# A conditioned attention and feed-forward block: mask and slopes as extra contraction rows, one key/value projection, other turns and halves, and a new order of all instructions

## The chip, the cores and the metric

The kernel runs on one core of a Trainium2 chip. Its time is the device time of one execution in microseconds, as the median of three runs. A core has a matrix engine (TensorE, PE in the profile, its weight loads PEld), VectorE (DVE), ScalarE (ACT) and GpSimd (POOL); SyncE (SP) only issues transfers. Each engine works through its own instruction queue in order, and they wait for each other on semaphores. Matrix products are written to PSUM, which has eight banks of 512 float32 per partition; the other data lie in SBUF.

## The reference

`x` has 32 batches of 32 positions with 256 features. The first condition replaces the features of each batch by a product with one of 8 small matrices and adds a bias over the time axis; attention with 16 heads of 16 dimensions and 4 shared key/value heads follows, with a causal mask and a slope of each head times the distance; then a second condition (one of 200 matrices) and a gated feed-forward with 1024 hidden features. Both are added to `x`.

```python
def cond(x, subjects, weights, bias):
    return jnp.einsum('bct,bcd->bdt', x, weights[subjects]) + bias[subjects][:, :, None]

def attn(x, Wq, Wkv, Wo, bo):
    q = (x @ Wq).reshape(B, T, 16, 16).transpose(0, 2, 1, 3)
    k, v = jnp.split(x @ Wkv, 2, axis=-1)          # 4 heads each
    scores = jnp.einsum('brgtd,bgsd->brgts', qg, k) / sqrt(16)
    bias = jnp.tril(idx[None, :] - idx[:, None]) * slopes[:, :, None, None]
    attn = softmax(where(causal, scores + bias, -inf))
    return einsum('brgts,bgsd->brgtd', attn, v).reshape(B, T, 256) @ Wo + bo

x = x + attn(cond(x, itok_B_0_7, cond_weights, fside_8xS_0), Wq, Wkv, Wo, bo)
x = x + ffn(cond2(x, itok_B_1_198, cond2_weights), w_gate, w_up, w_down)   # down(silu(gate(x)) * up(x))
```

## The kernel before

The 1024 rows of `x` (batch and position) lie as eight groups of 128 partitions, four batches in each. Two groups make a chunk; there are four chunks, `c` from 0 to 3, and `k` names the group in a chunk. For each chunk TensorE does `y_mm` (first condition, with a block-diagonal weight `w1bd`), `q_mm` and `kv_mm` (projections), `score_mm` (all heads of a batch in one matmul of 128 by 128, with keys and queries spread block-diagonally in `kbd` and `qz`), `turn_v` (transposes v), `pv_mm` (probabilities times values), `wo_mm` (output projection), `z_mm` (second condition, `w2bd`), and then for each of eight hidden tiles `up_mm(i)` (gate and up) and `down_mm(i)`, with `i = 8c + m`.

Products that need float32 accuracy are done in one of two ways. In the first, an instruction has float32 operands and shows as two MATMUL records. In the second, `three_passes`, both operands are split into a rounded half (`_hi`, cast on ScalarE) and what is left (`_lo`, subtracted on VectorE or GpSimd), and three fast matmuls are summed. Chunks 0 and 1 use the first way for the projections, everything in the feed-forward but the last tile's `down_mm` the second. An `up_mm` is 12 such matmuls of 256 columns, a `down_mm` 6.

The softmax of a group goes round the engines: VectorE turns the scores out of the bank and adds the mask and slopes (`row_max`, L590; for chunk 0 two matmuls `bias_scores`, L851, have put them into the bank instead), GpSimd subtracts the maximum (`shift`, L256), ScalarE takes the exponential (`exp`), VectorE sums (`row_sum`), GpSimd normalizes (`norm`, L265), VectorE turns it back (`turn_probs`). A hidden tile goes `tanh` (ScalarE), `gate` (VectorE, two instructions), `round_gated` (ScalarE), `low_gated` (GpSimd, L279). The residual `_lo` of the hidden weights is `low_weights`: tiles 0, 3, 5, 7 on GpSimd (L274), 1, 2, 4, 6 on VectorE (L585). `block_diagonal` (L532) multiplies gathered weights with a mask into `w1bd` and `w2bd`; the gathers are indirect transfers that GpSimd issues (L237).

The order on every engine is written out by hand: for chunks 0 and the ramp of chunk 1 as a list of calls, for the rest as a loop over `c` and `m` with conditions. On TensorE, for instance, the steady part reads

```python
            for i in range(MT, NCH * MT + LAG):
...
                if m == 0 and c + 1 < NCH:
                    score_mm(c + 1, 0, alo_ready, (c - 1) * CG + 1)
...
                if c < NCH:
                    up_mm(i)
...
                down_mm(i - LAG)
```

SP issues the loads in one row: index, `x`, the table of constants, the projection weights, then, after the first gathers have landed, the rest of `x` and the eight tiles of hidden weights.

## Time and profile before

| what | before |
|---|---|
| median of three runs | 137.56 us (137.19 to 137.65) |
| profiled execution, span | 136.1 us |
| TensorE busy | 127.3 us, 94% |
| VectorE, ScalarE, GpSimd busy | 88.3, 61.9, 76.2 us |
| chain that ended last | PE 81%, DVE 9%, DMA 3%, POOL 2% |

Times count from the span's start. Records of TensorE overlap: a matmul's record lasts until its end is modelled, so the time that one costs is read from the distance of starts or from the chain of waits, whose pieces follow each other without overlap. A float32 instruction counts as two in "x8". The granted clock is given as a share of 2.4 GHz; 0.50 is 1.2 GHz.

### The profile page before, as it was taken

Reading aid. Unit: us, or ns where it says so; the run is one execution under the profiler, and the core shown is the slowest. Engines: PE = TensorE matmul, PEld = TensorE weight load, DVE = VectorE, ACT = ScalarE, POOL = GpSimd, SP = SyncE. Lnnn points to the kernel's source line nnn. Section 1 sums busy time; section 2 is a strip of 40 time slices with the busy share of each in tenths; the row PEclk is TensorE's granted clock in tenths of the full one; section 3 lists DMA queues with packets and bytes.
Section 4 is the critical chain, followed back from the end, with each engine's and each line's share of the span. In section 5 each row is a group of like instructions: output and inputs, shape, how many; then the busy total and the mean of one; then the engine's idle time right before and its main releaser. Section 6 shows DMA issues by size and latency. Waiting matters only on the chain.

```text
span 136.1 us, 2487 instructions
## 1 busy us (share of the span) xinstructions
PE 127.3 (94%) x948; PEld 116.5 (86%) x948; DVE 88.3 (65%) x165; ACT 61.9 (45%) x142; POOL 76.2 (56%) x80
## 2 busy tenths in 40 slices
PE   6979999999994699999999999999999998999992
PEld 2346876989983699999999999999999998999990
DVE  1331599775999979758957658399686835344422
ACT  3011677899521565741563359225444522324310
POOL 4876037999924999882386558203936522323320
PEclk9995999999999999999999999999999999999999
DMA  3559991000000000000001100000020000002002
GB/s 85 198 152 317 378 387 67 5 0 10 2 5 0 0 2 0 14 10 0 0 0 38 44 0 12 0 5 0 0 72 10 0 0 0 7 0 77 0 5 77
DMA packets 4604, 6.74 MB, mean 49 GB/s; under 512 B 752, under 2 KB 3312, under 8 KB 4592
## 3 DMA queue, kind: packets, MB, share of 16 engines
q1 hardware_dynamic: 4080, 6.31, 13.6%
q0 software_dynamic: 512, 0.26, 0.9%
q8 instruction: 8, 0.13, 0.4%
q14 instruction: 4, 0.03, 0.1%
HBM read 5.52 MB, written 1.05 MB: 48 GB/s over the span
## 4 chain that ended last, share of the span: by engine, by line
PE 81%; DVE 9%; DMA 3%; POOL 2%; issue 1%; ACT 1%
PE bank_dn L966 15%; PE bank_gu L799 11%; PE bank_gu L801 11%; PE bank_gu L800 11%; PE bank_sp L885 5%; PE bank_sp L863 4%; DVE wf_lo L587 4%; PE bank_yz L791 3%; PE bank_gu L813 3%; PE bank_qo L813 3%; PE bank_kv L876 2%; DMA wc<-in_w_cond,idx 2%; PE bank_sp L854 2%; PE bank_yz L914 2%; PE bank_yz L966 2%; PE bank_qo L799 2%
## 5 line engine op out<-in xcount | busy, mean ns | idle before, releaser
L799 PE MATMUL bank_gu<-z_hi,wf_hi 128*128 128x256 f32 x128 | 37.5, 293 | 0.7 <-DVE z_lo L638 0.7
L801 PE MATMUL bank_gu<-z_hi,wf_lo 128*128 128x256 f32 x128 | 36.2, 283 | 0.0
L800 PE MATMUL bank_gu<-z_lo,wf_hi 128*128 128x256 f32 x128 | 36.1, 282 | 0.0
L281 POOL TENSOR_TENSOR g_lo<-gated,g_hi 128x256 fp32r<-128x256 f32 x31 | 23.9, 779 | 19.1 <-ACT g_hi L449 19.0
L799 PEld LDWEIGHTS bank_gu<-z_hi,wf_hi 128*128 128x128 f32 x128 | 24.4, 191 | 0.9 <-DVE z_lo L638 0.9
L644 DVE SCALAR_TENSOR_TENSOR silu<-th,bank_gu 128x256 f32<-128x256 f32 x32 | 13.2, 414 | 18.1 <-ACT th L445 18.1
L800 PEld LDWEIGHTS bank_gu<-z_lo,wf_hi 128*128 128x128 f32 x128 | 24.5, 191 | 0.0
L801 PEld LDWEIGHTS bank_gu<-z_hi,wf_lo 128*128 128x128 f32 x128 | 24.4, 191 | 0.0
L449 ACT CAST g_hi<-gated 128x256 fp32r<-128x256 f32 x31 | 12.4, 406 | 20.0 <-DVE gated L649 19.9
L262 POOL TENSOR_TENSOR sc<-sc,mx 128x512 f32<-128x512 f32 x8 | 8.5, 1063 | 22.9 <-DVE mx L599 22.9
L238 POOL DMA_INDIRECT wc<-in_w_cond,idx x16 | 16.3, 1020 | 5.3 <-issue 3.5
L445 ACT ACTIVATE th<-bank_gu 128x256 f32<-128x256 f32 x32 | 12.2, 384 | 15.1 <-PE bank_gu L801 14.6
L966 PE MATMUL bank_dn<-wf_hi,g_hi 128*128 128x256 f32 x55 | 16.0, 291 | 3.2 <-POOL g_lo L281 3.2
L966 PE MATMUL bank_dn<-wf_hi,g_lo 128*128 128x256 f32 x55 | 15.6, 283 | 0.0
L966 PE MATMUL bank_dn<-wf_lo,g_hi 128*128 128x256 f32 x55 | 15.5, 283 | 0.0
L649 DVE SCALAR_TENSOR_TENSOR gated<-silu,bank_gu 128x256 f32<-128x256 f32 x32 | 13.5, 421 | 1.1
L966 PEld LDWEIGHTS bank_dn<-wf_hi,g_hi 128*128 128x128 f32 x55 | 10.5, 192 | 3.4 <-POOL g_lo L281 3.4
L271 POOL TENSOR_TENSOR sc<-sc,rs 128x512 f32<-128x512 f32 x8 | 8.5, 1067 | 5.7 <-DVE rs L610 5.6
L966 PEld LDWEIGHTS bank_dn<-wf_lo,g_hi 128*128 128x128 f32 x55 | 10.5, 192 | 0.0
L966 PEld LDWEIGHTS bank_dn<-wf_hi,g_lo 128*128 128x128 f32 x55 | 10.5, 191 | 0.0
L587 DVE TENSOR_TENSOR wf_lo<-wf,wf_hi 128x768 fp32r<-128x768 f32 x4 | 8.5, 2134 | 0.0
L863 PEld LDWEIGHTS bank_sp<-qz,kbd 128*128 128x128 f32 x64 | 7.7, 192 | 0.9 <-issue 0.5
(113 smaller groups left out, 254.9 us busy)
## 6 DMA issues: line engine op xcount, KB each, us to landing
wf<-in_w_ffn SPq DMA_DIRECT2D x8, 384.0 KB, 8.1
out_x<-x SPq DMA_DIRECT2D x3, 256.0 KB, 2.2
x_sb<-in_x SPq DMA_DIRECT2D x2, 256.0 KB, 2.8
wqkv_sb<-in_w_qkv SPq DMA_DIRECT2D x1, 512.0 KB
x_sb<-in_x SPq DMA_DIRECT2D x1, 512.0 KB, 7.8
wc<-in_w_cond,idx POOLq DMA_INDIRECT x16, 5.7
wo_sb<-in_w_o SPq DMA_DIRECT2D x1, 256.0 KB
out_x<-x SPq DMA_DIRECT2D x2, 128.0 KB, 1.8
```

The lines of the kernel that those rows point to most:

```text
L238: pool.indirect_dma_start(dst[:, grp, :], None, table_rows, bass.IndirectOffsetOnAxis(ap=idx[:, col + grp:col + grp + 1], axis=0)).then_in ...
L281: pool.tensor_tensor(g_lo[:, i % GRING, :], gated[:, i % GRING, :], g_hi[:, i % GRING, :].bitcast(F32), ALU.subtract).then_inc(glo_ready, 1)
L445: act.activation(th[:, i % 2, :], bank_gu[i % 2][:, 0:CT], ACT.Tanh, scale=0.5).then_inc(tanh_ready, 1)
L449: act.copy(g_hi[:, i % GRING, :], gated[:, i % GRING, :]).then_inc(ghi_ready, 1)
L587: dve.tensor_tensor(wf_lo[:, m, :], wf[:, m, :], wf_hi[:, m, :].bitcast(F32), ALU.subtract).then_inc(wlo_dve, 1)
L644: dve.scalar_tensor_tensor(out=silu2[:, i % 2, :], in0=th[:, i % 2, :], scalar=1.0, in1=bank_gu[i % 2][:, 0:CT], op0=ALU.add, op1=ALU.mult ...
L649: dve.scalar_tensor_tensor(out=gated[:, i % GRING, :], in0=silu2[:, i % 2, :], scalar=0.5, in1=bank_gu[i % 2][:, CT:2 * CT], op0=ALU.mult, ...
L799: pe.matmul(dst, l_hi, r_hi, start=(n == 0), stop=False)
L800: pe.matmul(dst, l_hi, r_lo, start=False, stop=False)
L801: last = pe.matmul(dst, l_lo, r_hi, start=False, stop=(n == len(lhs) - 1))
L863: last = pe.matmul(bank_sp[k][:, b * P:(b + 1) * P], kbd[:, k * GB + b].rearrange("p g s -> p (g s)"), qz[:, k * GB + b].rearrange("p r j ...
L966: last = pe.matmul(down_bank(c, k), g[:, i % GRING, k * P:(k + 1) * P], w[:, m, 2 * C:3 * C], start=(m == 0 and n == 0 and (k == 0 or c == ...
```

## The change

It does the following.

- **Scores.** `kbd` and `qz` become `kx` and `qx`, with 104 contraction rows instead of 128: 64 rows of keys and queries, 32 rows that carry the mask, 8 that carry slopes and distances. The last 40 are constant and are loaded once by four transfers (two for each of two buffers, `c % 2`). The additions on VectorE and the two `bias_scores` go.
- **k and v.** They come out of one projection of 128 columns instead of two, k in the lower 64 partitions and v in the upper. VectorE turns v (`v_turn`) and ScalarE puts it into place (`v_out`, four copies of 32 partitions); `turn_v` on TensorE and the four scaled copies `v_blocks` go.
- **Value products.** The stationary operand has 64 columns instead of 128. The eight matmuls of a chunk write to one bank, alternately its lower and its upper 64 partitions.
- **First condition.** For chunks 0 and 1 a selection matrix (`select`, VectorE) and a matmul (`sel_mm`) with the whole table of 8 matrices take the place of four gathers.
- **Weights.** All eight `low_weights` are on GpSimd.
- **Buffers.** `x1` and `x_sb` are one; `z_hi` and `z_lo` have room for all chunks; the scores of chunk 1 and some first results use other banks.
- **Order.** Every engine's order is new and written out call by call to the end. The first loads of `x` and of the bias rows are issued by ScalarE; SP issues without a wait.

```diff
+GD = KVH * HD
+KROWS = GD + T + 2 * KVH
...
+def score_rows():
...
+    k_mask = np.broadcast_to((s[:, None] == s)[:, None, :], (T, KVH, T))
+    k_slope = (g[:, None] == g)[:, :, None] * s.astype(np.float32)
...
+    q_mask = np.broadcast_to(np.where(s[:, None] > s, np.float32(MASKED), np.float32(0))[:, None, :], (T, REP, T))
+    q_slope = np.broadcast_to(slopes[r].T[:, :, None], (KVH, REP, T))
+    q_t = -slopes[r].T[:, :, None] * s.astype(np.float32)
...
-        qz = sb("qz", [P, CB, 2, RH, T])
-        kbd = sb("kbd", [P, CB, KVH, T])
+        qx = sb("qx", [P, 2, CB, 2, RH, T])
+        kx = sb("kx", [P, 2, CB, KVH, T])
...
+            def load_rows(par):
+                sp.dma_start(kx[GD:KROWS, par].rearrange("p b g s -> p b (g s)"),
+                             rows[:, 0:1, :].to_broadcast([KROWS - GD, CB, P])).then_inc(ld_rows, 16)
+                sp.dma_start(qx[GD:KROWS, par].rearrange("p b r j t -> p b (r j t)"),
+                             rows[:, 1:2, :].to_broadcast([KROWS - GD, CB, P])).then_inc(ld_rows, 16)
...
+            def v_out(c):
+                act.wait_ge(vt_ready, c + 1)
...
                 for g in range(KVH):
-                    last = act.activation(vbdT[:, :, g, :], kv_bank(c, 1), ACT.Copy, scale=head_mask[:, g:g + 1])
-                last.then_inc(vbdT_ready, 1)
+                    src = GD + T * (g // 2)
+                    last = act.copy(vbd[T * g:T * (g + 1), c % 2, :, g, :], vt[src:src + T, :, g % 2, :])
+                last.then_inc(v_ready, 1)
...
+            def select(c):
+                dve.wait_ge(ld_idx, 16)
+                dve.wait_ge(ld_tab, 16)
+                for kt in range(2):
+                    last = dve.scalar_tensor_tensor(
+                        out=selected[:, c, kt],
...
+            def spread_selected(c):
+                dve.wait_ge(pe_sel, c + 1)
...
+            def v_turn(c):
+                dve.wait_ge(pe_kv, c + 1)
+                if c > 0:
+                    dve.wait_ge(v_ready, c)
+                dve.transpose(vt[GD:P].rearrange("p b h d -> p (b h d)"), bank_kv[GD:P, 0:CT]).then_inc(vt_ready, 1)
...
-                if c > 0:
-                    dve.tensor_tensor(v, v, alibi.unsqueeze(1).to_broadcast([P, GB, P]), ALU.add).then_inc(s_biased, 1)
-                    dve.wait_ge(s_biased, n + 1 - CG)
...
+            def sel_mm(c):
+                pe.wait_ge(sel_ready, c + 1)
+                pe.wait_ge(ld_wtab, 16)
+                for k in range(CG):
+                    for kt in range(2):
+                        last = pe.matmul(SEL_BANK[c][:, k * T:(k + 1) * T],
+                                         selected[:, c, kt, k * GB:(k + 1) * GB, :].rearrange("p b c -> p (b c)"),
+                                         wtab[:, kt, :], start=(kt == 0), stop=(kt == 1))
...
-                for n, done in enumerate((pe_k, pe_v)):
-                    (plain_y if c < PLAIN else project_y)(
-                        c, kv_bank(c, n).rearrange("p b t -> p (b t)"), C + n * P).then_inc(done, 1)
+                (plain_y if c < PLAIN else split_y)(c, bank_kv[:, 0:CT], C).then_inc(pe_kv, 1)
...
-            def pv_mm(c, k):
-                pe.wait_ge(pT_ready, c * CG + k + 1)
+            def pv_mm(c):
+                pe.wait_ge(pT_ready, (c + 1) * CG)
...
                 for b in range(GB):
-                    last = pe.matmul(bank_sp[k][:, b * P:(b + 1) * P], vbd[:, c % 2, k * GB + b, :],
-                                     pT[:, c % 2, k * GB + b, :], start=True, stop=True)
+                    for k in range(CG):
+                        last = pe.matmul(pv_bank(c)[GD * k:GD * (k + 1), b * P:(b + 1) * P],
+                                         vbd[:, c % 2, k * GB + b].rearrange("p g d -> p (g d)"),
+                                         pT[:, c % 2, k * GB + b, :], start=True, stop=True, skip_group_check=True)
...
+            z_mm(3)
+            up_mm(23)
+            down_mm(19)
+            down_mm(20)
+            up_mm(24)
```

What the new order changes is shown at three places, as the lists of instructions on an engine: line, operation, result and operands, size, count.

GpSimd from its first gather on, before. `sc<-sc,mx` is `shift`, `sc<-sc,rs` is `norm`, `x<-x_sb,bo_sb` is `add_bo`.

```order
L238 DMA wc<-in_w_cond,idx 128x32 x8
L262 TENSOR_TENSOR sc<-sc,mx 128x512 x2
L271 TENSOR_TENSOR sc<-sc,rs 128x512 x2
L253 TENSOR_TENSOR x<-x_sb,bo_sb 128x512
L276 TENSOR_TENSOR wf_lo<-wf,wf_hi 128x768
L293 TENSOR_TENSOR wqkv_lo<-wqkv_sb,wqkv_hi 128x1024
L238 DMA wc<-in_w_cond,idx 128x32 x2
L276 TENSOR_TENSOR wf_lo<-wf,wf_hi 128x768
L297 TENSOR_TENSOR wo_lo<-wo_sb,wo_hi 128x512
L289 TENSOR_TENSOR y_lo<-yT,y_hi 128x512
L253 TENSOR_TENSOR x<-x_sb,bo_sb 128x512
L262 TENSOR_TENSOR sc<-sc,mx 128x512 x2
```

The same engine after the change, from the first `norm` on:

```order
L317 TENSOR_TENSOR sc<-sc,rs 128x512 x2
L322 TENSOR_TENSOR wf_lo<-wf,wf_hi 128x768 x2
L309 TENSOR_TENSOR sc<-sc,mx 128x512 x2
L322 TENSOR_TENSOR wf_lo<-wf,wf_hi 128x768 x2
L317 TENSOR_TENSOR sc<-sc,rs 128x512 x2
L301 TENSOR_TENSOR x_sb<-x_sb,bo_sb 128x512
L322 TENSOR_TENSOR wf_lo<-wf,wf_hi 128x768 x2
L335 TENSOR_TENSOR y_lo<-yT,y_hi 128x512
L327 TENSOR_TENSOR g_lo<-gated,g_hi 128x256
L339 TENSOR_TENSOR wqkv_lo<-wqkv_sb,wqkv_hi 128x768
L322 TENSOR_TENSOR wf_lo<-wf,wf_hi 128x768
L327 TENSOR_TENSOR g_lo<-gated,g_hi 128x256 x3
```

Ahead of these stand ten gathers (eight before), then `wo_lo`, the two first `shift` and an `add_bo`; eight weight subtractions stand in this queue where four stood, seven of them in this piece.

TensorE from the first condition to the turn of v, before:

```order
L791 MATMUL bank_yz<-w1bd,x_sb 128x128 x4
L778 MATMUL bank_dn<-side_of,ones 128x256
L854 MATMUL bank_sp<-gated,tab 128x512
L813 MATMUL bank_qo<-yT,wqkv_sb 128x256 x2
L813 MATMUL bank_kv<-yT,wqkv_sb 128x256 x2
L813 MATMUL bank_gu<-yT,wqkv_sb 128x256 x4
L863 MATMUL bank_sp<-qz,kbd 128x128 x4
L854 MATMUL bank_sp<-gated,tab 128x512
L863 MATMUL bank_sp<-qz,kbd 128x128 x4
L876 MATMUL bank_kv<-tab,vbdT 128x128 x4
```

And after the change, to the first scores:

```order
L913 MATMUL bank_gu<-wtab,gated 128x32 x4
L924 MATMUL bank_gu<-side_of,ones 128x256
L924 MATMUL bank_dn<-side_of,ones 128x256
L938 MATMUL bank_yz<-w1bd,x_sb 128x128 x4
L913 MATMUL bank_sp<-wtab,gated 128x32 x4
L957 MATMUL bank_kv<-yT,wqkv_sb 128x256 x2
L957 MATMUL bank_qo<-yT,wqkv_sb 128x256 x2
L957 MATMUL bank_gu<-yT,wqkv_sb 128x256 x2
L938 MATMUL bank_yz<-w1bd,x_sb 128x128 x4
L1012 MATMUL bank_sp<-qx,kx 128x128 x8
```

The two matmuls of 512 columns with the mask (L854) and the turn (L876) are gone, one pair of projection matmuls too; two groups of selection matmuls (L913) are new.

VectorE around the second chunk's sum with the output projection (`x<-bank_qo,x` is `x1_out(1)`), before:

```order
L572 TENSOR_TENSOR a_lo<-bank_sp,a_hi 64x2x128 x4
L644 SCALAR_TENSOR_TENSOR silu<-th,bank_gu 128x256
L649 SCALAR_TENSOR_TENSOR gated<-silu,bank_gu 128x256
L627 TENSOR_TENSOR x<-bank_qo,x 128x512
L644 SCALAR_TENSOR_TENSOR silu<-th,bank_gu 128x256
L649 SCALAR_TENSOR_TENSOR gated<-silu,bank_gu 128x256
L638 TENSOR_TENSOR z_lo<-bank_yz,z_hi 128x512
```

And after:

```order
L704 TENSOR_TENSOR a_lo<-bank_sp,a_hi 64x2x128 x4
L742 TENSOR_TENSOR x_sb<-bank_qo,x_sb 128x512
L650 TENSOR_TENSOR w2bd<-wc,tab 128x256
L683 TENSOR_TENSOR kx<-bank_kv,tab 64x1024
L759 SCALAR_TENSOR_TENSOR silu<-th,bank_gu 128x256
L764 SCALAR_TENSOR_TENSOR gated<-silu,bank_gu 128x256
```

The block diagonal `w2bd` of chunk 1 (`diagonal2(1)`) stood ten instructions earlier, ahead of `turn_probs(1,0)`; now it stands right behind `x1_out(1)`, and `k_out(2)` and `gate(4)` behind it.

## Rows read from the trace of the kernel before

**Rows 1.** The page, chain that ended last, share of the span by engine.

```profile
PE 81%; DVE 9%; DMA 3%; POOL 2%; issue 1%; ACT 1%
```

**Rows 2.** Waits of TensorE: who waited for whom, us in total, times, longest.

```profile
PE bank_dn L966 <- POOL g_lo L281: 3.2, 1, 3.2
...
PE bank_gu L799 <- DVE z_lo L638: 0.7, 1, 0.7
```

**Rows 3.** The chain in order of time: start us, us, engine, result, line, count.

```profile
9.62 1.89 PE bank_sp L854 x2
...
16.97 0.86 PE bank_sp L854 x2
...
20.80 1.05 PE bank_dn L778 x2
...
48.38 0.12 PE bank_gu L800
...
58.77 0.89 PE bank_yz L914 x8
...
80.63 0.89 PE bank_sp L885 x8
...
88.17 1.79 PE bank_sp L863 x16
...
92.11 0.44 PE bank_kv L876 x4
...
132.56 0.45 PE bank_dn L966 x2
```

**Rows 4.** Time line of GpSimd: start us, us, instruction, count, idle before.

```profile
3.03 1.12 POOL L238 DMA_INDIRECT wc<-in_w_cond,idx  x1 [1.34 <-DVE idx L668]
...
12.06 0.94 POOL L238 DMA_INDIRECT wc<-in_w_cond,idx  x1 [0.30 <-issue]
18.53 1.15 POOL L262 TENSOR_TENSOR sc<-sc,mx 128x512 f32<-128x512 f32 x1 [5.52 <-DVE mx L599]
...
21.99 2.24 POOL L271 TENSOR_TENSOR sc<-sc,rs 128x512 f32<-128x512 f32 x2 [0.67 <-DVE rs L610]
...
37.01 1.30 POOL L253 TENSOR_TENSOR x<-x_sb,bo_sb 128x512 f32<-128x512 f32 x1
...
47.80 0.97 POOL L281 TENSOR_TENSOR g_lo<-gated,g_hi 128x256 fp32r<-128x256 f32 x1
```

**Rows 5.** Stretches: busy PE, PEld, DVE, ACT, POOL, granted clock, DMA share, GB/s.

```profile
10.00:10.50 0.50, 0.50 (x2) 0.06 (x1) 0.19 (x1) 0.00 (x0) 0.50 (x1) 0.50 0.88 330
...
42.00:44.00 2.00, 0.31 (x3) 0.10 (x1) 1.93 (x4) 0.63 (x1) 0.66 (x2) 1.00 0.00 0
```

**Rows 6.** Time line of TensorE, first instruction of `up_mm(0)`.

```profile
31.14 0.47 PE L799 MATMUL bank_gu<-z_hi,wf_hi 128*128 128x256 f32 x1
```

**Rows 7.** GpSimd's groups by line and shape: count, busy us, mean ns, idle before.

```profile
L281 POOL TENSOR_TENSOR g_lo<-gated,g_hi 128x256 fp32r<-128x256 f32 x31 | 23.9, 779 | 19.1 <-ACT g_hi L449 19.0
...
L262 POOL TENSOR_TENSOR sc<-sc,mx 128x512 f32<-128x512 f32 x8 | 8.5, 1063 | 22.9 <-DVE mx L599 22.9
L276 POOL TENSOR_TENSOR wf_lo<-wf,wf_hi 128x768 fp32r<-128x768 f32 x4 | 7.4, 1838 | 0.0
...
L297 POOL TENSOR_TENSOR wo_lo<-wo_sb,wo_hi 128x512 fp32r<-128x512 f32 x1 | 1.3, 1315 | 0.0
```

**Rows 8.** Time line of VectorE: start us, us, instruction, count.

```profile
30.96 0.94 DVE L587 TENSOR_TENSOR wf_lo<-wf,wf_hi 128x768 fp32r<-128x768 f32 x1
...
34.17 4.97 DVE L587 TENSOR_TENSOR wf_lo<-wf,wf_hi 128x768 fp32r<-128x768 f32 x1
...
47.82 0.36 DVE L535 TENSOR_TENSOR w2bd<-wc,tab 128x256 f32<-128x256 f32 x1
...
50.19 0.42 DVE L649 SCALAR_TENSOR_TENSOR gated<-silu,bank_gu 128x256 f32<-128x256 f32 x1
50.53 1.22 DVE L581 TENSOR_TENSOR kbd<-bank_kv,tab 128x1024 f32<-128x1024 f32 x1
```

956 lines of the change are left out of this document (556 added, 400 removed).

## The prediction

> **What bounds the kernel now.** I read the chain of waits first: TensorE holds 81% of it, VectorE 9% [rows 1]. Then TensorE's own waits: only two are long, 3.2 us for GpSimd's `g_lo` and 0.7 us for VectorE's `z_lo` [rows 2]. So from the middle of the kernel on, time is the sum of TensorE's instructions, and whatever leaves TensorE there leaves the total. Last I read the time lines of GpSimd and VectorE for the first 60 us, because there TensorE works on small pieces that hang on the softmax of the first two chunks, and in the changed order it may run out of work. The kernel therefore has two parts with different limits: a **ramp** up to the end of `z_mm(1)` at 58.77 + 0.89 = 59.66 us, and a **rest** of 133.01 - 59.66 = 73.35 us (last matmul group 132.56 + 0.45) [rows 3]. Behind the last matmul lie 136.1 - 133.0 = 3.1 us that the change does not touch.
>
> **The change part by part: the rest.** These are sums of chain rows at full clock [rows 3].
> - `turn_v` goes (VectorE turns v): in chunks 2 and 3 that is 4 groups of four at 0.44 = 1.76 us.
> - One k/v projection for two: one half of `kv_mm(3)`, 6 matmuls at 0.12 = 0.72 us.
> - `score_mm(2,0)` is issued earlier, ahead of `up_mm(7)`: half of 1.79 = 0.89 us moves from the rest into the ramp. Nothing is saved; it is counted below in the ramp.
> - `z_mm(3)` is now followed by `up_mm(23)`, `down_mm(19)` and `down_mm(20)` before `up_mm(24)` needs `z_lo`: 1.43 + 2 x 0.72 us of work cover the cast and the subtraction, so the 0.7 us wait goes [rows 2].
> - Value products: the same eight matmuls per chunk with the same 128 columns streamed, but 64 output rows each, alternately into the lower and the upper half of the bank. No row shows such a pair. Nearest is the value product itself, 0.89 per four matmuls [rows 3]: if pairs don't overlap, nothing is gained. If each pair runs at once, two chunks save 2 x 0.89 = 1.78. Switching shapes can cost: `bias_mm(2)`, with 8 rows instead of 128, takes 1.05 for what a full-height matmul of the same 512 columns does in 0.86, so 0.19 each [rows 3]; twice makes 0.4 of loss. With ends of -1.78 and +0.4 I take half the gain, 0.9, since nothing in the trace decides.
>
> The Trainium skill (TensorEngine Tiling (Array Packing), Key Properties) says that tiles of the array execute in parallel, and that changing the tiling mode drains the engine; by it the gain would be nearly whole and the total some 0.9 us lower. No run here shows the first; the 0.19 agrees with the second.
>
> Rest: 73.35 - 0.89 - 1.76 - 0.72 - 0.7 - 0.9 = 68.4 us. VectorE and GpSimd have room: VectorE loses the six additions of the mask and four weight subtractions, and GpSimd has done all weights by then. So I cost their remaining work at nothing; if that cover failed, each microsecond would show as a TensorE wait for `gated` or `g_lo`.
>
> **The ramp.** On TensorE it loses both mask matmuls (1.89 and 0.86), four `turn_v`, the v half of the projections and four warming matmuls; with 3.2 us of waiting that is over 9 us [rows 2, 3]. But this gain counts only as far as GpSimd delivers, and there I walk the new order.
>
> *Start.* The weights of chunks 0 and 1 now come from a selection matmul instead of a gather, so `y_mm(0)` no longer waits as it did until the first pair of gathers had landed. TensorE can begin a microsecond or two earlier. This is not what comes out: GpSimd now issues ten gathers ahead of anything else, where it issued eight. The eight start from 3.03 to 12.06, so 1.29 apart [rows 4]; the ten end at about 15.5, `low_wo` takes 1.31, and the first `shift` begins at 16.8 instead of 18.53 [rows 4, 7]. TensorE's scores are ready earlier than that even if the clock drops as it did before: it was granted 0.50, that is 1.2 GHz, around 10 us, after the gap ahead of `y_mm(0)`, and the first mask matmul took 1.89 instead of 0.86 [rows 3, 5]. One such fall hides behind GpSimd's gathers. The four transfers of score rows, on which all scores wait, end some 2.8 MB after the start of all loading; at the 330 GB/s of the stretch at 10 us [rows 5], from about 2 us on, that is 10.5, and they hide in the same place unless they land after 14 us or so. So a gain of 1.7 us.
>
> *To `up_mm(0)`.* From the first `shift` to the end of the second `norm` the old kernel took 18.53 to 24.2 [rows 4]; by the new one, with `add_bo(0)` now in a pause between them, 16.8 to 22.5. From there to `up_mm(0)` it took 6.9 us, to 31.14 [rows 6]. The new one has the shorter `y_mm(2)` where `q_mm(1)` stood, but ScalarE copies out the values only behind three weight casts and the blocks of v; I take 7.1: `up_mm(0)` at 29.6.
>
> *GpSimd's row.* All eight `low_weights` are on GpSimd now (four were on VectorE). From 22.5 its queue reads: two `low_weights`, two `shift`, two `low_weights`, two `norm`, `add_bo`, two `low_weights`, `y_low`, `low_gated(0)`, `low_qkv` (now 768 columns), `low_weights(6)`, `low_gated(1)` and `(2)`.
> At 1.84 for each 768-column subtraction (8 of them), 1.06 for each of four shifts and norms, 1.30 for the two of 512 columns and 0.78 for three `low_gated` [rows 4, 7], this is 14.7 + 4.2 + 2.6 + 2.3 = 23.8; neighbours overlap by some 0.05 (VectorE's last two rows show 50.19 + 0.42 against a next start at 50.53 [rows 8]), sixteen times 0.8. So 23.0 us, to 45.5. TensorE follows it closely: `up_mm(5)` waits for the sixth weight at about 38, `wo_mm(1)` follows the low half of the values at about 40, `kv_mm(2)` and `q_mm(2)` end at 44.5.
>
> *A wait that the change adds.* `diagonal2(1)` on VectorE stands right behind `x1_out(1)`, at about 42.3, and reads two operands from SBUF while GpSimd's row runs. The rows show what happens then: the weight subtraction that started at 34.17 took 4.97 us, until the `add_bo` that ended GpSimd's row (37.01 + 1.30) was over [rows 4, 8]. I expect the same: it gets in at the first gap of GpSimd, before `low_gated(3)`, which waits for a cast that stands behind `q_out(2)` on ScalarE, so at 45.5. Queued behind it on VectorE are `k_out(2)` (1.22) and `gate(4)` (two instructions of 0.42) [rows 8], and TensorE waits for both: `z_mm(1)` at 45.9, `up_mm(6)` at 45.5 + 0.36 + 1.22 + 0.84 = 47.9. Then `up_mm(6)`, `score_mm(2,0)`, two `down_mm`, `up_mm(7)`: 1.43 + 0.89 + 1.43 + 1.43 = 5.2, so the ramp ends at 53.1.
>
> The Trainium skill (SBUF — State Buffer, Who interferes with whom) states that a VectorE instruction with two SBUF inputs and a GpSimd instruction that reads SBUF contend for a pair of ports, which the one that starts first holds for its whole instruction. By that rule the block would wait for one instruction, not for a row of them. The 4.97 differs: VectorE was passed over at several boundaries. By the rule the block would get in behind `low_weights(6)`, two `low_gated` earlier, and the time would be 124.5; this lies in the first rival.
>
> **Sum.** 53.1 + 68.4 + 3.1 = 124.6 us of span. The profiled execution had 136.1 where the median is 137.56, so 1.4 lie around the span: **126.0 us**. With no overlap of value products 126.9, with the whole of it 125.1, with switching losses 127.3.
>
> **The rivals.**
> - *The block gets in early.* If GpSimd lets VectorE in between two instructions, behind `low_weights(6)` at 45.5 - 2 x 0.78 = 44.0, `up_mm(6)` comes 1.5 us earlier: 124.5. It can be still earlier: at 47.82 a block diagonal took only 0.36, although a `low_gated` started at 47.80: it slipped in and GpSimd took 0.97 where the mean is 0.78 [rows 4, 7, 8]. If `diagonal2(1)` does so at 42.3, `z_mm(1)` follows `q_mm(2)` at 44.5 and `up_mm(6)` at 45.4 comes 2.5 us earlier: 123.5, with overlapping value products 122.6.
> - *GpSimd's row has no gap.* If `low_gated(3)` finds its operand ready, the block waits out `low_weights(7)` too: 0.8 + 1.8 = 2.6 more, and later diagonals may meet the same once more. 128.6 to 131.
> - *The clock falls in the ramp.* TensorE idles for about 3 us before `score_mm(1,0)`, because `q_out(1)` stands behind the softmax of chunk 0 on ScalarE. At 1.2 GHz the 5 to 6 us of small matmuls to `up_mm(0)` take up to twice as long, partly under other waits: 2 to 3 us, 128 to 129. Against it: the wait of 3.2 us at 42 left the clock at 1.00 [rows 5].
> - *It doesn't shorten the ramp at all*: GpSimd and the softmax give the same 59.66. Then only the terms of the rest remain, 1.76 + 0.72 + 0.7 + 0.9 = 4.1: 133.5.
> - *Slower.* GpSimd is the one place where all eight weights stand in a row. If its subtractions stretch as the one on VectorE did (by 4.0 us, from 0.94 for another one), every `up_mm` of chunk 0 waits. The gain is 137.6 - 126.0 = 11.6 us; over eight weights it is gone from 1.45 us each, and at 1.8 each the time is 126.0 + 14.4 = 140.4. Against it: GpSimd's four weights took 1.84 in the mean beside a busy VectorE [rows 7], and VectorE now has only six block diagonals and the start with two such operands.
>
> **How the numbers follow.** Forecast (125 to 127.3) 0.43; early block 0.22; no gap 0.17; clock 0.08; no ramp gain 0.05; slower mechanism 0.05, of which 0.01 within 0.3%. A difference of 0.3% is about what this measurement can tell from none. Faster 0.95, same 0.01, slower 0.04. The range runs from the early block with overlap, less half a microsecond for handovers that I cost too high, to nearly the far end of the no-gap case: 122.0 to 130.5; about 0.06 lies below and 0.13 above.
>
> **What would show it.** GpSimd's first `shift` at 16 to 18 us; `up_mm(0)` at 28 to 31; `diagonal2(1)` above 2 us long, beginning near 42; TensorE's eight value products of a chunk in 0.9 to 1.1 us (overlap) or 1.8 (none); end of `up_mm(7)` near 53; no TensorE wait above 0.5 us after that. Wrong would be a gap-free TensorE from 30 us on (the row of GpSimd is no limit), a granted clock of 0.5 after 14 us, or scores that wait for the transfer of their rows.

## The result

| | before | after |
|---|---|---|
| time, median | 137.61 us (137.19 to 141.74, 4 runs) | 130.06 us (129.05 to 130.92, 4 runs) |
| ratio to before | | 0.946, 95% interval 0.939 to 0.953 |
| profiled execution, span | 136.1 us | 129.1 us |
| TensorE busy | 127.3 us, 94% | 118.2 us, 92% |
| VectorE, ScalarE, GpSimd busy | 88.3, 61.9, 76.2 us | 80.7, 55.4, 76.8 us |

The kernel is 5.4% faster. Executions of one kernel spread over some us, and the ratios leave out those more than 1.5% above its fastest. The forecast was 126.0 us with a range of 122.0 to 130.5; the time lies inside, 4 us above the point and 0.4 below the upper end. In the span the miss is 129.1 - 124.6 = 4.5 us.

The page of after gives the chain that ended last by engine, against [rows 1], and the waits of TensorE, against [rows 2] (engine, result and line, who was waited for, us in total, times, longest):

```profile
PE 78%; DVE 7%; ACT 6%; DMA 3%; issue 2%; SPq 1%
```

```profile
PE bank_gu L913 <- DMA wtab<-in_w_cond: 2.1, 1, 2.1
PE bank_dn L1037 <- ACT gated L489: 1.7, 1, 1.7
PE bank_sp L1012 <- issue: 1.3, 1, 1.3
...
PE bank_gu L945 <- DVE gated L764: 0.8, 1, 0.8
PE bank_sp L1012 <- DVE kx L683: 0.4, 1, 0.4
```

The waits of 3.2 and 0.7 us of [rows 2] are gone. The new ones above 0.3 us all lie in the first 53 us. The chain in order of time (start us, us, what), against [rows 3]:

```profile
13.44 1.88 PE bank_kv L957 x4
15.38 0.45 issue
15.83 0.42 DVE w1bd L642
16.25 1.25 DVE w1bd L650
17.50 1.14 DVE kx L683
18.64 0.14 issue
18.78 2.02 PE bank_sp L1012 x16
...
48.07 2.23 DVE w2bd L650
50.29 1.13 DVE kx L683
...
57.79 0.89 PE bank_sp L1012 x8
...
70.36 1.02 PE bank_sp L1024 x16
71.38 0.91 PE bank_dn L1110 x6
...
125.61 0.45 PE bank_dn L1110 x2
```

The first lines are the start: the k/v projection at a slow pace, then three VectorE steps in a row (w1bd L642 is `spread_selected(1)`, w1bd L650 `diagonal1(2)`, kx `k_out(0)`) before the first scores at 18.78. At 48.07 stands `diagonal2(1)`, at 57.79 the end of the ramp (`up_mm(7)` ends, `score_mm(2,1)` begins), at 70.36 the eight value products of chunk 2 in 1.02 us, where four took 0.89 [rows 3]; the `down_mm` behind them takes 0.91 us, where others take 0.72. GpSimd's time line, against [rows 4] (start us, us, instruction, count, idle before):

```profile
14.88 0.94 POOL L286 DMA_INDIRECT wc<-in_w_cond,idx  x1 [0.30 <-issue]
15.93 1.28 POOL L343 TENSOR_TENSOR wo_lo<-wo_sb,wo_hi 128x512 fp32r<-128x512 f32 x1
21.46 1.05 POOL L309 TENSOR_TENSOR sc<-sc,mx 128x512 f32<-128x512 f32 x1 [4.25 <-DVE mx L714]
...
25.04 2.06 POOL L317 TENSOR_TENSOR sc<-sc,rs 128x512 f32<-128x512 f32 x2
...
48.59 1.42 POOL L327 TENSOR_TENSOR g_lo<-gated,g_hi 128x256 fp32r<-128x256 f32 x2
51.90 0.73 POOL L327 TENSOR_TENSOR g_lo<-gated,g_hi 128x256 fp32r<-128x256 f32 x1 [1.89 <-ACT g_hi L511]
```

Here the prediction's steps can be set against what came:

| step | predicted | after | difference |
|---|---|---|---|
| gathers and `low_wo` done, first `shift` could begin | 16.8 | 17.2 | +0.4 |
| first `shift` | 16.8 | 21.46 | **+4.7** |
| second `norm` ends | 22.5 | 27.10 | +4.6 |
| GpSimd's row from there to its first gap | 23.0 us | 50.01 - 27.10 = 22.9 us | -0.1 |
| first `shift` to the end of the ramp | 36.3 us | 57.79 - 21.46 = 36.3 us | 0.0 |
| rest, to the last matmul | 68.4 us | 126.06 - 57.79 = 68.3 us | -0.1 |
| tail | 3.1 us | 3.0 us | -0.1 |

The whole miss stands in one line. GpSimd was ready at 17.2, as said, and then stood idle for 4.25 us, because VectorE had no row maximum for it. So the question for the experiments is what holds the first scores until 18.78; the other questions are whether the value products overlap, and what `diagonal2(1)` waits for.

### The profile page after: what moved, and what is told of

Read it like the earlier page. It is cut to its first block, busy times and chain, and to the rows that moved or that the text cites. A ratio compares the mean times of both kernels' runs of the same rounds, so it can differ in the third digit from the quotient of the medians.

```text
span 129.1 us, 2377 instructions
## 1 busy us (share of the span) xinstructions
PE 118.2 (92%) x898; PEld 109.6 (85%) x898; DVE 80.7 (62%) x162; ACT 55.4 (43%) x134; POOL 76.8 (59%) x80
## 4 chain that ended last, share of the span: by engine, by line
PE 78%; DVE 7%; ACT 6%; DMA 3%; issue 2%; SPq 1%
PE bank_dn L1110 15%; PE bank_gu L945 12%; PE bank_gu L946 11%; PE bank_gu L947 11%; PE bank_sp L1012 4%; PE bank_yz L938 3%; DMA wtab<-in_w_cond 3%; PE bank_sp L1024 2%; PE bank_kv L957 2%; PE bank_yz L1110 2%; DVE kx L683 2%; PE bank_yz L1057 2%; DVE w2bd L650 2%; ACT wf_hi L423 2%; PE bank_qo L945 2%
## 5 line engine op out<-in xcount | busy, mean ns | idle before, releaser
L327 POOL TENSOR_TENSOR g_lo<-gated,g_hi 128x256 fp32r<-128x256 f32 x31 | 22.5, 739 | 29.0 <-ACT g_hi L511 29.0
L945 PE MATMUL bank_gu<-z_hi,wf_hi 128*128 128x256 f32 x128 | 36.9, 288 | 0.9 <-DVE gated L764 0.8
L946 PE MATMUL bank_gu<-z_lo,wf_hi 128*128 128x256 f32 x128 | 36.2, 283 | 0.0
L947 PE MATMUL bank_gu<-z_hi,wf_lo 128*128 128x256 f32 x128 | 36.2, 283 | 0.0
L507 ACT ACTIVATE th<-bank_gu 128x256 f32<-128x256 f32 x32 | 12.2, 383 | 30.5 <-PE bank_gu L947 30.4
L286 POOL DMA_INDIRECT wc<-in_w_cond,idx x12 | 11.7, 973 | 4.8 <-issue 3.2
L322 POOL TENSOR_TENSOR wf_lo<-wf,wf_hi 128x768 fp32r<-128x768 f32 x8 | 14.5, 1838 | 0.0
L511 ACT CAST g_hi<-gated 128x256 fp32r<-128x256 f32 x31 | 11.8, 403 | 6.3 <-DVE gated L764 6.0
L1110 PEld LDWEIGHTS bank_dn<-wf_hi,g_hi 128*128 128x128 f32 x55 | 10.5, 191 | 0.3 <-DVE x_sb L771 0.2
L1110 PEld LDWEIGHTS bank_dn<-wf_lo,g_hi 128*128 128x128 f32 x55 | 10.5, 192 | 0.0
L1110 PEld LDWEIGHTS bank_dn<-wf_hi,g_lo 128*128 128x128 f32 x55 | 10.5, 191 | 0.0
L1012 PE MATMUL bank_sp<-qx,kx 104*128 104x128 f32 x56 | 7.3, 279 | 1.7 <-issue 1.3
```

The lines of the kernel that those rows point to most:

```text
L286: pool.indirect_dma_start(dst[:, grp, :], None, table_rows, bass.IndirectOffsetOnAxis(ap=idx[:, col + grp:col + grp + 1], axis=0)).then_in ...
L322: pool.tensor_tensor(wf_lo[:, m, :], wf[:, m, :], wf_hi[:, m, :].bitcast(F32), ALU.subtract).then_inc(wlo_ready, 1)
L327: pool.tensor_tensor(g_lo[:, i % GRING, :], gated[:, i % GRING, :], g_hi[:, i % GRING, :].bitcast(F32), ALU.subtract).then_inc(glo_ready, 1)
L507: act.activation(th[:, i % 2, :], bank_gu[i % 2][:, 0:CT], ACT.Tanh, scale=0.5).then_inc(tanh_ready, 1)
L511: act.copy(g_hi[:, i % GRING, :], gated[:, i % GRING, :]).then_inc(ghi_ready, 1)
L945: pe.matmul(dst, l_hi, r_hi, start=(n == 0), stop=False)
```

## Experiments

Each kernel is the changed one with the edit shown. TensorE's granted clock falls at other places in each trace, mostly in the first 36 us and once at 53 us, so traces are compared stage by stage. `first_wo` is the output projection of chunk 0, `a_out(0)` ScalarE's copy of the value products that it reads.

### The changed kernel once more

> The changed kernel once more, beside the three variants, so that they can be compared with it on the same chip. 129 to 131 us. Its marks in the first trace: selection matmul starts at 6.0, GpSimd's first shift at 21.5, ramp ends (second scores of chunk 2) at 57.8 us. If the start is what varies between its runs (129.1 and 130.9), the marks of this trace shift together by up to 2 us and the distance from the first shift to the end stays at 107.6.

131.08 us (128.82 to 132.45), span 130.6. The first `shift` came at 22.52 and the end of the ramp at 59.31, 36.8 us later. In this execution the clock also fell behind TensorE's wait for `a_out(0)` (stretch, then busy PE, PEld, DVE, ACT, POOL, granted clock, DMA share, GB/s):

```profile
32.00:34.00 2.00, 2.00 (x6) 1.62 (x6) 0.62 (x2) 1.96 (x4) 2.00 (x3) 0.58 0.00 0
```

The two `first_wo` took 1.59 and 1.91 us, against 1.13 and 1.03 in the first execution. This is the rival "the clock falls in the ramp", at a place 5 us behind the one named. From the first `shift` to `y_mm(2)` it took 14.4 us, against 12.7 in the first execution: such a fall, where it comes, costs 1.7 us there. At the end of the ramp only 0.5 of it is left (36.8 against 36.3).

### Clock alone: a longer warming block

```diff
-            keep_warm(6)
+            keep_warm(11)
```

> Eleven warming matmuls instead of six, so that TensorE is busy until the table of matrices lands at 5.9 us. Theory: the start is late because its small matmuls run at 1.2 GHz from 6 to 16 us (selection 1.89, bias 2.0, first condition 2.0, k/v 1.88 us where full speed gives 0.9, 1.2, 0.9, 0.9). Then they shrink, the first shift comes 2 to 4 us earlier than 21.5, and the time falls by as much: 126 to 128. Rival: the clock falls again in the gaps, as it did in the old kernel at 9.7 us, and the first shift moves by less than 1 us: 129 to 130. Second rival: the ramp is bound by GpSimd's gathers and the first shift can't come before 17.3.

131.8 us (130.91 to 136.15), ratio 0.953 (0.941 to 0.964): no gain. The start did become faster on TensorE, `y_mm(1)` ended at 15.6 and not at 18.4, but the first `shift` came at 21.64. TensorE now waits 3.3 us for the spread keys, and VectorE's time line shows what stands ahead of them:

```profile
PE bank_sp L1012 <- DVE kx L683: 3.3, 1, 3.3
```

```profile
15.68 2.01 DVE L650 TENSOR_TENSOR w1bd<-wc,tab 128x256 f32<-128x256 f32 x1 [1.45 <-DMA wc<-in_w_cond,idx]
17.61 1.21 DVE L683 TENSOR_TENSOR kx<-bank_kv,tab 64x1024 f32<-64x1024 f32 x1
```

`diagonal1(2)`, needed only by `y_mm(2)` at 36 us, stands ahead of `k_out(0)`: it waits 1.45 us for its gather to land and then takes 2.01 instead of 0.42, because GpSimd's `low_wo` runs until 17.4. So the start has a second limit, VectorE's queue, just behind the first.

### Two weight residuals in GpSimd's pause

Two weight residuals go behind `low_wo`, ahead of the first `shift`, into GpSimd's pause; their casts go ahead of the first projections' copies on ScalarE.

```diff
             low_wo()
+            low_weights(1)
+            low_weights(3)
             shift(0, 0)
```

> Residuals of the hidden tiles 1 and 3 on GpSimd ahead of the first shift, in its pause from 17.2 to 21.5 us, and their casts on ScalarE ahead of the first queries; the waits count in the new order. Theory: GpSimd's row (27.0 to 50.0) sets the ramp; it becomes 3.6 us shorter and the ramp ends 2.5 to 3.6 us earlier: 126 to 127.5. Rival: only the two casts in front of the first value copies on ScalarE count (1.5 us): 128 to 128.6. Third: the ramp is set by the chain of the softmax, and nothing is gained: 129 to 130.

136.25 us (134.13 to 139.88). Filling GpSimd's idle time made the kernel slower: its two fastest executions, 134.1 and 134.2 us, are some 4 us above the changed kernel's 130.06. VectorE's and GpSimd's time lines:

```profile
16.00 5.27 DVE L651 TENSOR_TENSOR w1bd<-wc,tab 128x256 f32<-128x256 f32 x1
21.19 1.21 DVE L684 TENSOR_TENSOR kx<-bank_kv,tab 64x1024 f32<-64x1024 f32 x1
```

```profile
16.19 1.28 POOL L344 TENSOR_TENSOR wo_lo<-wo_sb,wo_hi 128x512 fp32r<-128x512 f32 x1
17.42 3.56 POOL L323 TENSOR_TENSOR wf_lo<-wf,wf_hi 128x768 fp32r<-128x768 f32 x2
25.23 1.05 POOL L310 TENSOR_TENSOR sc<-sc,mx 128x512 f32<-128x512 f32 x1 [4.25 <-DVE mx L715]
```

`diagonal1(2)` took 5.27 us, until the last of three GpSimd instructions was over, although its record begins 0.19 us ahead of the first of them; and all that stands behind it on VectorE came as much later. This is the 4.97 of [rows 8] made at will.

### VectorE's queue alone, and with the clock

`k_out(0)` and `y_out(1)` ahead of `diagonal1(2)`; `low_wo` behind `low_weights(1)`. The second kernel has `keep_warm(11)` as well.

```diff
-            diagonal1(2)
             k_out(0)
             y_out(1)
+            diagonal1(2)
```

> Two moves: on VectorE k_out(0) and y_out(1) stand ahead of diagonal1(2), and on GpSimd low_wo stands behind low_weights(1) and not ahead of the first shift. Theory A (two limits side by side): with this alone the keys are spread some 1.2 us earlier, at 16.2 us, but TensorE, at the pace of the lower clock, is busy with y_mm(1) until 18.4 us and the first scores begin only 0.4 us earlier; first shift at about 21.0 us, the kernel 0 to 1 us faster than the changed one. Theory B (VectorE's queue is the only limit of the start): first shift at about 20 us, 1.4 us faster. Against both: low_wo, 1.3 us, now stands in GpSimd's full row and gives 1.3 us back.

> The moves of the kernel with k ahead, and the warming block of eleven matmuls and not six. Theory A: neither edit alone was worth 1 us, since TensorE's pace and VectorE's queue end within half a microsecond of each other; together they are worth what both shorten, first shift at 17.5 to 18.5 us, 3 us earlier than the changed kernel's 21.5, and the kernel takes 127 to 128.5 us. Theory B (the start is not what the missing 4.7 us are): the first shift comes earlier and the end does not, 130 to 131 us, with a later wait grown by as much.

Queue alone: 132.32 us (131.52 to 132.83), ratio 0.958 (0.950 to 0.967). The first `shift` came at 20.57, 0.9 earlier, between the two theories; the scores followed `y_mm(1)` on TensorE without a gap, at 17.88. But `low_wo`, 1.3 us, now stands in GpSimd's row, `diagonal2(1)` waited longer (below), and the clock fell at 53.2 us (granted 0.50 until 56.6), inside `up_mm(6)`.

Queue and warming: 131.59 us (131.12 to 132.83), ratio 0.957 (0.947 to 0.967); first `shift` at 21.69. Both theories expected it earlier. The warming block filled the gap until the table had landed at 5.9, and TensorE was at the slow pace all the same, `kv_mm(0)` 2.05 us and `first_q_mm(0)` 1.92, until 17.4 us. The longer block does not bring the higher clock in every execution; in the kernel with warming alone it had come, and held until about 10 us.

### Three limits and two later ones

`k_out(0)` first and eleven warming matmuls as above, the table's transfer ahead of W_o's, `diagonal2(1)` ahead of the first `row_max`, and dummy matmuls behind the value products of chunk 0:

```diff
             pv_mm(0)
+            keep_warm(7, 3)
             first_wo_mm(0)
```

> The kernel with k ahead and the longer warming, and three more edits: the selection table's transfer ahead of W_o's, diagonal2(1) ahead of the first row_max, and seven idle matmuls between the value products of chunk 0 and the first output projection, where TensorE stands idle for 1.7 us. If the second fall of the clock (seen in some executions behind that gap) follows from the idleness, first_wo stays at 1.0 to 1.1 us in every execution and y_mm(2) begins 2.5 to 3 us earlier than the changed kernel's 34.2 us; with diagonal2(1) out of the way of GpSimd's row some 1.3 us more; total 125 to 127 us. If the clock falls all the same, or another wait takes the place of diagonal2(1)'s, 127 to 129 us.

130.47 us (130.12 to 130.68), ratio 0.947 (0.940 to 0.955), above both expectations. The clock held through the projections of chunk 0, which were done at 12.2 us, 5.3 us earlier than in the changed kernel. Then came a third limit:

```profile
PE bank_yz L940 <- DMA x_sb<-in_x: 2.4, 1, 2.4
...
PE bank_sp L1014 <- DMA qx<-in_rows: 0.2, 1, 0.2
```

```profile
16.00:18.00 2.00, 1.75 (x8) 1.46 (x8) 1.02 (x2) 0.00 (x0) 0.00 (x0) 0.50 1.06 349
```

`x` of chunk 1 landed at 14.7 and the score rows at 17.0, behind three tiles of feed-forward weights in the loading order. In that wait the clock fell to 0.50, and the scores took 3.78 us instead of 2.02. `diagonal2(1)`, now ahead of the first `row_max`, waited 1.43 us for its gather and was done at 19.68, 0.6 us behind the first group's scores, and the first `shift` came at 21.12. Behind it the two `first_wo` took 1.13 and 1.03, but the changed kernel's first execution has the same without dummy matmuls: what they are worth stays open.

### `diagonal2(1)` early

It is moved from behind `x1_out(1)` to ahead of `row_max(0,0)`.

> One move on VectorE: the block diagonal of the second condition for chunk 1 ahead of the first row maximum, into a pause of GpSimd, instead of behind the sum with the output projection, where it took 2.23 us waiting for GpSimd's row. Theory: this wait is on the path, the ramp ends 1.9 us earlier and the time falls by 1.7 to 2.0 us. Rival: TensorE waits there for the weight residuals anyway (GpSimd's row ends at 50.0), and less than 0.7 us is gained.

129.91 us (129.71 to 131.38), ratio 0.941 (0.933 to 0.948): the same time as the changed kernel. It took 0.42 us at its new place. From the start of `up_mm(0)` to `score_mm(2,1)` it is 21.3 us, against 22.5 in the changed kernel's first execution. But this execution had a fall of the clock at 32 us (granted 0.50), ahead of `up_mm(0)`, which began 15.3 us behind the first `shift` and not 13.6. From the first `shift` to `score_mm(2,1)` it is 36.5 us against 36.2, and nothing is gained. In eight executions `diagonal2(1)` stood at its old place (times in us, starts read from the time line; the last column has the stretch at a granted clock of 0.50 between the first scores and `score_mm(2,1)`):

| kernel | took | got in | `up_mm(0)` to `score_mm(2,1)` | first `shift` to `score_mm(2,1)` | clock at 0.50 |
|---|---|---|---|---|---|
| warming | 0.67 | behind the GpSimd instruction that was running | 21.2 | 36.5 | 20.3 to 23.7 |
| queue and warming | 0.67 | behind the one that was running | 21.2 | 36.5 | 31.1 to 34.5 |
| two weights in the pause | 0.67 | behind the one that was running | 21.2 | 35.6 | 23.7 to 27.1 |
| no alternation (below) | 0.88 | behind the one that was running | 21.7 | 35.7 | no |
| changed kernel, again | 1.03 | behind the `low_gated` that began with it | 21.3 | 36.6 | 32.3 to 35.7 |
| `a_out` first (below) | 2.01 | at GpSimd's first gap | 22.3 | 36.2 | no |
| changed kernel | 2.23 | at GpSimd's first gap | 22.5 | 36.2 | no |
| queue alone | 3.21 | at GpSimd's first gap | 25.1 | 39.0 | 53.2 to 56.6 |

The first and the last of the table, VectorE's line and GpSimd's:

```profile
49.87 0.67 DVE L650 TENSOR_TENSOR w2bd<-wc,tab 128x256 f32<-128x256 f32 x1
```

```profile
48.42 1.84 POOL L322 TENSOR_TENSOR wf_lo<-wf,wf_hi 128x768 fp32r<-128x768 f32 x1
50.22 1.62 POOL L327 TENSOR_TENSOR g_lo<-gated,g_hi 128x256 fp32r<-128x256 f32 x2
```

```profile
47.44 3.21 DVE L650 TENSOR_TENSOR w2bd<-wc,tab 128x256 f32<-128x256 f32 x1
```

```profile
47.12 1.87 POOL L322 TENSOR_TENSOR wf_lo<-wf,wf_hi 128x768 fp32r<-128x768 f32 x1
48.93 1.43 POOL L327 TENSOR_TENSOR g_lo<-gated,g_hi 128x256 fp32r<-128x256 f32 x2
```

In the first the block is done at 50.54, 0.3 behind the end of the weight subtraction, and the two `low_gated` take 1.62 together; in the last it is passed over twice, they take 1.43, and it is done at 50.65, in the gap behind them. Both of the prediction's cases occur with the same instructions. What an early entry is worth is not shown: in four of the five executions that have it `up_mm(0)` was late behind a fall of the clock, 14.4 to 15.3 us after the first `shift` and not 13.6 to 14.0, so the distance from there is short for that reason too. Without a fall the early one is 0.5 us shorter from the first `shift` (35.7 against 36.2), and it has another edit as well. In the last row the fall of the clock took 1.5 us, from the start of `up_mm(6)` to `score_mm(2,1)`.

### No alternation of the value products

```diff
-                for b in range(GB):
-                    for k in range(CG):
+                for k in range(CG):
+                    for b in range(GB):
```

> The value products are issued as before the change, four for one half of PSUM and then four for the other, and nothing else differs from the changed kernel. If products on alternating halves run side by side, the eight of a chunk go back from 1.0 us to about 1.8 us: 0.8 us each for value products of chunks 0, 1, 2 and 3, of which all four lie on TensorE's full row, so the kernel takes 2.4 to 3.2 us longer than the changed kernel (133 to 134 us). If the 1.0 us has another cause (the values' new layout, the order of the loads of weights), the eight stay at 1.0 us and the time stays within 1 us of the changed kernel's 130 to 131 us.

131.7 us (130.8 to 132.0), ratio 0.955 (0.945 to 0.964). The chain shows the eight of chunk 2:

```profile
70.03 1.51 PE bank_sp L1024 x16
71.55 0.91 PE bank_dn L1110 x6
```

1.02 becomes 1.51, in chunks 1 and 3 as well (1.53 and 1.51). So neither expectation is right: alternation is worth 0.5 us a chunk, and with the halves one after the other they are still 0.3 faster than the 1.78 of [rows 3]. Of this 0.2 is given back by the `down_mm` behind them, 0.91 us as with alternation and not 0.72; the rest was not taken apart. In the same execution the score rows landed late, and TensorE waited 1.9 us for them, the third limit again:

```profile
PE bank_sp L1012 <- DMA qx<-in_rows: 1.9, 1, 1.9
```

### ScalarE's queue in the ramp

```diff
-            v_out(1)
             a_out(0)
+            v_out(1)
```

> One swap in ScalarE's order: a_out(0) stands ahead of v_out(1). In the changed kernel the four copies of v_out(1), 1.2 us, stand ahead of a_out(0) and the chain of waits runs through them; TensorE waits 1.7 us for a_out(0). Theory A (the ramp is bound by this queue): first_wo begins 1.0 us earlier, the gap shrinks to about 0.7 us, and the kernel gains 1 us where TensorE alone sets the rest. Theory B (GpSimd's full row sets the end of the ramp through diagonal2(1)): first_wo begins 1 us earlier, diagonal2(1) is still not done before GpSimd's first gap, and what is gained is given back as a longer wait of z_mm(1): within 0.5 us of the changed kernel's 130 to 131 us.

131.1 us (130.44 to 132.18), ratio 0.946 (0.936 to 0.956): the same time as the changed kernel, and by neither mechanism. The wait for `a_out(0)` fell from 1.7 to 0.8 us, as expected, and another took its place:

```profile
PE bank_yz L938 <- DVE z_lo L748: 1.3, 1, 1.3
...
PE bank_dn L1037 <- ACT gated L489: 0.8, 1, 0.8
```

ScalarE is full there. `v_out(1)`, put behind `a_out(0)`, stands with two casts ahead of `first_z_out(0)`, and `y_mm(2)` waits for what follows from that. Reordering a full queue passed the wait on.

### The whole start redone

All three limits at once. The loads are in the order of their need, with the score rows of the two buffers on a semaphore each:

```diff
+            load_wtab()
+            load_wqkv()
             load_wo()
-            load_wtab()
-            load_wf(3)
-            load_wf(1)
-            load_wqkv()
-            load_wf(7)
             load_rows(0)
             load_x(1)
+            load_wf(0)
             load_rows(1)
```

VectorE's start:

```diff
             y_out(0)
-            diagonal2(0)
-            side_rows(2)
             v_turn(0)
             spread_selected(1)
-            diagonal1(2)
             k_out(0)
+            diagonal2(0)
+            side_rows(2)
             y_out(1)
             row_max(0, 0)
+            diagonal1(2)
             row_max(0, 1)
+            diagonal2(1)
```

The first kernel has eleven warming matmuls, the second six.

> The three limits of the start taken away together. Transfers: the projection's weights, W_o, the rows of the scores for chunk 0 (with a semaphore of their own) and x of chunk 1 stand ahead of all weights of the feed-forward. VectorE: v_turn(0), spread_selected(1) and k_out(0) stand ahead of what waits for gathers, diagonal1(2) behind row_max(0,0), diagonal2(1) behind row_max(0,1). Clock: warming with eleven matmuls. Also a_out(0) ahead of v_out(1), two roundings of weights ahead of the first exp, gather2(1) ahead of gather1(3), low_wo behind low_weights(1). Theory A (the prediction failed at the first shift alone, and the start has three limits that end within 1 us of each other): first shift at 15.8 to 16.5 us, right behind the last gather, scores at 13.3 us with no wait for rows, end of up_mm(7) near 51 us, and a time of 122 to 125 us. Theory B (GpSimd's row or ScalarE's queue takes over): first shift at 16 us, but y_mm(2) not before 31 us, 127 to 129 us.

> The same kernel with the warming block of six matmuls, as in the changed kernel. It tells the clock apart from the two others: TensorE then stands idle from 3.9 us until the selection table has landed. If the clock of the start costs what the changed kernel shows (sel_mm 1.9 us and not 1.05, kv_mm 1.9 and not 1.0), first scores at 16 to 17.5 us and first shift at 18 to 19.5 us, 2 to 3 us later than with the longer warming, total 125 to 127.5 us. If the transfers and VectorE's queue were the limits and the clock only went along, first shift at 16 to 17 us and the same time within 1 us.

Long warming: 126.91 us (124.47 to 128.08). Short warming: 129.39 us (127.64 to 131.72), ratio 0.928 (0.913 to 0.943). TensorE waits for no transfer and no VectorE step in the start of the first; it goes from matmul to matmul, and its pace alone sets the first `shift`: 19.13 in the first, 20.69 in the second. In both that is later than theory A has it, since TensorE worked at the slow pace: in the first the granted clock fell to 0.50 at 8.1 us, in the second the matmuls were slow from the start to 16 us. The short warming is 1.6 us later, and not 2 to 3. Behind the first `shift` the chain of both follows GpSimd's row, and `y_mm(2)` begins at 32.48 in the first, as theory B has it. The fall shows in the row of the stretch, and the time line gives the duration that goes with it:

```profile
10.00:12.00 2.00, 2.00 (x8) 1.73 (x8) 0.00 (x0) 0.00 (x0) 1.70 (x2) 0.50 1.14 246
```

```profile
10.57 2.05 PE L957 MATMUL bank_kv<-yT,wqkv_sb 128*128 128x256 f32 x4
```

### With ScalarE's ramp in another order

On top of the kernel with long warming:

```diff
             a_out(0)
-            v_out(1)
-            round_weights(4)
-            round_weights(5)
             first_z_out(0)
             first_z_out(1)
             exp(1, 0)
             exp(1, 1)
+            round_weights(4)
+            v_out(1)
+            round_weights(5)
```

> The kernel with the whole start redone, and one more move on ScalarE: first_z_out(0) and (1) and the two exp of chunk 1 stand right behind a_out(0), and round_weights(4), v_out(1) and round_weights(5) behind these. With a_out(0) merely ahead of v_out(1) TensorE's wait for a_out(0) fell from 1.7 to 0.8 us, and a new wait of y_mm(2) for z_low, 1.3 us, took its place, since ScalarE's queue had only changed its order. Theory A (ScalarE's queue is what the end of the ramp waits for): y_mm(2) waits 0.2 us and begins 1.1 us earlier relative to the first shift (12.2 us behind it and not 13.3), and the time falls by 1 us against the kernel with the start redone, to 123.5 to 126 us, the lower end where the clock holds through the start. Theory B (GpSimd's row bounds the ramp): y_mm(2) begins earlier, but up_mm(4) or diagonal2's successor waits for GpSimd's weights, and the time stays at 124.5 to 127 us.

125.94 us (124.81 to 127.65, 6 runs), ratio 0.911 (0.902 to 0.919): 9% faster than the kernel before, and the lowest median of all. In its profiled execution (span 123.6) the clock held through the start, and this shows what the three limits cost together. TensorE's `kv_mm(0)`, and the chain at the first `shift`:

```profile
9.73 1.13 PE L957 MATMUL bank_kv<-yT,wqkv_sb 128*128 128x256 f32 x4
```

```profile
15.16 0.94 POOL wc L286
16.11 0.01 issue
16.12 0.06 POOLq L309 x2
16.18 0.04 issue
16.22 1.12 POOL sc L309
```

The first `shift` at 16.22 follows the last gather without a pause: GpSimd's gathers are the limit now, as the prediction had it. `y_mm(2)` begins 12.2 us behind it and its wait is 0.2, as theory A expected. But from there to the end of the ramp it takes 23.7 us, against 22.4 in the kernel that it is built on: `tanh(0)` now stands behind two casts and `v_out(1)`, and `up_mm(2)` waits 1.4 us for `gate(0)`:

```profile
PE bank_gu L945 <- DVE gated L764: 1.4, 1, 1.4
```

Again the wait has moved along ScalarE's queue: from the first `shift` to the end of the ramp it is 35.9 us, against 35.7. So the trace shows no gain by this edit; what it shows is the start at a held clock. A version with `tanh(0)` ahead of `round_weights(5)` was not run.

## Why the prediction was right, and where it was wrong

**Direction and range: right, the range in part by luck.** The steps of the table behind the first `shift` held within 0.1 us. TensorE's own work sets the rest, and the ramp goes by GpSimd's row. But the range reached to 130.5 for the rival "GpSimd's row has no gap", which did not come (the gap is at 50.01). What filled it was a late start, which had no rival of its own; and two of the four executions, 130.92 us each, lie above it.

**The rest, 68.4 us: right, by terms that are off both ways.** Eight value products take 1.02 us, where half the gain (0.9 us over two chunks) was taken; the two chunks saved 2 x (1.78 - 1.02) = 1.5 us. The Trainium skill (TensorEngine Tiling (Array Packing), Key Properties) has tiles that execute in parallel; the 1.02 against 1.51 without alternation agrees. Against this gain the switching loss, which the prediction priced at 0.19 twice and left out of the sum, came as well: the `down_mm` behind the value products takes 0.91 us and not 0.72, in both chunks. And the eight scores of chunk 3 take 1.92 us (before 1.79 [rows 3]). So 68.4 + 0.9 - 1.5 + 0.4 + 0.1 = 68.3, as measured.

**To `up_mm(0)`: 12.8 us behind the first `shift`, measured 13.6.** It was said that ScalarE copies the values out only behind three casts and the blocks of v; TensorE's wait for it, 1.7 us, was in the sum with too little. It cost nothing at the end of the ramp, which GpSimd's row sets.

**GpSimd's row, 23.0 us: right, 22.9.** The eight weights did not stretch there: the slower mechanism did not come.

**`diagonal2(1)`: right in this execution, and a matter of chance.** It was blocked until GpSimd's first gap (48.07 + 2.23 = 50.30, the gap at 50.01), and `up_mm(6)` followed 2.1 us later. But in five of eight executions it got in behind the instruction that was running. The Trainium skill (SBUF — State Buffer, Who interferes with whom) has the port pair locked for one instruction, and by that the block gets in at the next boundary; the five agree, the three others and the 5.27 us do not, since there the block was passed over at two boundaries. What decides was not found. The first rival, with 0.22, should have had about a half. Its gain of 1.5 us and more was not seen: from the first `shift` the five are 0.6 us shorter at most.

**The clock in the ramp, 0.08: too low.** It fell behind the start of the first scores and ahead of `up_mm(0)` in five of the thirteen traces of the changed kernel and its variants. Its price was too high: in the changed kernel's second execution, with the block early, 0.5 us are left at the end of the ramp, and not 2 to 3.

**The start: wrong, and the whole of the miss.** The failed step reads "One such fall hides behind GpSimd's gathers", with the transfers of the score rows said to "hide in the same place". GpSimd's part was right (17.2 for 16.8), but the first scores were to be ready before it, and they began only at 18.78, so the first `shift` came 4.7 us late. Two of the prediction's three signs of being wrong came: a clock of 0.5 after 14 us (first execution until 16 us, by the durations; second at 32 us) and, without alternation, scores that waited 1.9 us for their rows. Three things were mis-sized:

- *The clock.* One fall was put at the price of [rows 5], a matmul of 1.89 instead of 0.86. In after the slow pace lasts from 6 to about 16 us, over all the small matmuls: `kv_mm(0)` 2.05 us against 1.13 where the clock held. It was not one fall, but a higher clock that came late. The granted clock column does not show it there:

```profile
10.00:12.00 2.00, 2.00 (x11) 2.00 (x11) 0.07 (x1) 0.96 (x3) 1.70 (x2) 1.00 0.85 170
```

The column reads 1.00, and the same instruction takes the same 2.05 us under 0.50 in the redone start. The trace holds no record of the clock before 16.2 us here, and without one the column prints 1.00; so in the first us only the durations tell. Of the thirteen traces seven have their first record only at 15.6 to 18.8 us, and slow matmuls until then; six have it at 4.0 to 6.7 us. With eleven warming matmuls it is early in four of five, with six in two of eight. With the redone start a held clock is worth 19.13 - 16.22 = 2.9 us of the first `shift`.
- *VectorE's queue.* The start was walked on GpSimd and TensorE alone. `diagonal1(2)`, blocked by `low_wo` (1.33 instead of 0.42 us), stood ahead of `k_out(0)`. The prediction knew the mechanism and looked for it at 42 us, and not at 16.
- *The transfers.* They were to end at 10.5 us, with 2.8 MB at 330 GB/s. The row above has 170 GB/s in that stretch at a DMA share of 0.85. The last landing that the trace records for the score rows is at 17.7 us, and from 2 us to there the rate is 253 GB/s, which makes 4.0 MB. So both the bytes moved by then and the rate were off. In the ten executions with this loading order they land at 16.8 to 18.8.

In the changed kernel VectorE's keys were ready at 18.64, TensorE came free at 18.41, and the score rows had landed at 17.7: three limits within 1 us of each other. So warming alone moved the first `shift` by +0.2 us and the queue alone by -0.9 (the transfers alone were not tried), and all together, with the clock held, by -5.2 us, to 16.22, near the predicted 16.8. The end of the ramp is then 52.1 (predicted 53.1) and the time of that execution 125.4 (predicted 126.0); that kernel has other edits too, `diagonal2(1)` early among them.
